# Sums on the DMA queues and a turn by DMA in an eight-core attention and expert kernel

**Trace summary.** How to read it: one execution, slowest core, us unless ns; L and a number is a source line. 1 busy time by engine, 2 the same in 40 slices (tenths; PEclk the granted TensorE clock), 3 DMA queues, 4 the chain that set the end, 5 groups by cost and what they waited for, 6 DMA issues and landing times.

```text
span 428.2 us, 10938 instructions; the slowest of 8 cores (425.3 to 428.2 us)
## 1 busy us (share of the span) xinstructions
PE 398.4 (93%) x2729; PEld 262.5 (61%) x2729; DVE 386.0 (90%) x1499; ACT 339.3 (79%) x1074; POOL 359.7 (84%) x572
## 2 busy tenths in 40 slices
PE   5998798799999999999999999999999999989982
PEld 4676576667766666666666666666665655544420
DVE  4369779999999999999999999999989999888877
ACT  3366755578889898888888889888888877977983
POOL 6457634749999899999998999998889888989984
PEclk9999989999999999999999999999999999999998
DMA  5522201000011111111111011000000000010011
GB/s 166 92 65 66 58 15 48 25 2 28 26 49 52 49 51 52 51 50 51 51 51 43 10 51 51 26 26 27 25 28 27 26 26 27 25 52 25 26 50 49
DMA packets 11185, 18.40 MB, mean 43 GB/s; under 512 B 1267, under 2 KB 3059, under 8 KB 11124
## 3 DMA queue, kind: packets, MB, share of 16 engines
q1 hardware_dynamic: 10980, 17.51, 13.4%
q10 hardware_dynamic: 144, 0.20, 0.2%
HBM read 9.31 MB, written 8.39 MB: 41 GB/s over the span
## 4 chain that ended last, share of the span: by engine, by line
PE 68%; DVE 11%; ACT 7%; issue 7%; POOL 6%; DVEq 0%; ACTq 0%; POOLq 0%
PE pq L466 10%; PE px L512 10%; PE px L514 9%; PE px L513 9%; PE t L378 8%; PE t L429 5%; DVE acc L1054 4%; ACT prod L654 3%; PE t L384 3%; POOL xn L753 2%; DVE st L903 1%; PE pk L415 1%; PE px L466 1%; PE pq L401 1%; PE pq L403 1%
## 5 line engine op out<-in xcount | busy, mean ns | idle before, releaser
L654 ACT ACTIVATE prod<-px,gate 128x128 f32<-128x128 f32 x512 | 148.6, 395 | 13.8 <-PE px L514 12.7
L1054 DVE SCALAR_TENSOR_TENSOR acc<-px,gate,acc 128x128 f32<-128x128 f32 x312 | 107.2, 343 | 1.8
L512 PE MATMUL px<-we_h,x2h 128*128 128x512 f16 x256 | 96.9, 379 | 5.4 <-DVE acc L1054 3.0
L514 PE MATMUL px<-we_h,x2l 128*128 128x512 f16 x256 | 97.0, 379 | 0.0
L513 PE MATMUL px<-we_l,x2h 128*128 128x512 f16 x256 | 97.0, 379 | 0.0
L805 POOL TENSOR_TENSOR prod<-prod 128x1280 f32<-128x1280 f32 (+1 forms) x31 | 86.2, 2780 | 4.7 <-ACT prod L654 4.7
L753 POOL TENSOR_SCALAR xn<-xa,nmean,rs 128x128 f32<-128x128 f32 x128 | 55.4, 448 | 20.9 <-ACT rs L608 20.9
L770 POOL TENSOR_SCALAR xn<-x,nmean,rs 128x128 f32<-128x128 f32 x128 | 55.4, 447 | 0.2 <-ACT rs L608 0.2
L466 PE MATMUL pq<-mix,qt 128*128 128x256 f32 x224 | 54.3, 385 | 0.0
L813 POOL TENSOR_TENSOR prod<-prod 128x640 f32<-128x640 f32 (+1 forms) x31 | 46.0, 1483 | 0.1
L1054 DVE SCALAR_TENSOR_TENSOR acc<-px,gate,x 128x128 f32<-128x128 f32 x104 | 36.1, 347 | 10.5 <-PE px L514 9.9
(11 more groups left out here) (169 smaller groups left out, 971.5 us busy)
## 6 DMA issues: line engine op xcount, KB each, us to landing
xa<-in_x SPq DMA_DIRECT2D x32, 256.0 KB, 2.7
out<-acc SPq DMA_DIRECT2D x31, 256.0 KB, 2.0
prod<-in_L_ffn_expert_w SPq DMA_DIRECT2D x1, 512.0 KB
out<-acc SPq DMA_DIRECT2D x2, 128.0 KB, 1.7
wq<-in_L_conv_w_qkv ACTq DMA_DIRECT2D x1, 192.0 KB, 3.6
wo<-in_L_conv_w_out SPq DMA_DIRECT2D x1, 64.0 KB, 4.6
bo<-in_L_conv_b_out SPq DMA_DIRECT2D x1, 64.0 KB, 6.1
ln_s<-in_L_conv_ln_scale SPq DMA_DIRECT2D x1, 64.0 KB, 9.3
```

Source lines behind the costliest of these rows:

```text
L512: mm(bank, hi, we_h[:, w], start=True, stop=False)
L514: mm(bank, lo, we_h[:, w], start=False, stop=True).then_inc(S["exps" if half else "expv"], 1)
L654: last = af(prod[:, m % 2, e, tile_of(t)], unit_bank(m, 2 * t + 1)[:, e * P:(e + 1) * P], ACT.Copy, scale=gate[:, m % 2, t, HALF + e:HALF ...
L1054: v.scalar_tensor_tensor(out=a, in0=unit_bank(m, 2 * t)[:, e * P:(e + 1) * P], scalar=gate[:, m % 2, t, e:e + 1], in1=x2[:, m % X2, tile_o ...
```

**Starting point.**

| what | value |
|---|---|
| time, median of 3 | 428.9 us |
| the profiled execution: its time, and the span of its slowest core | 429.99 us, 428.2 us |
| spans of the eight cores | 425.3 to 428.2 us |
| busy over the span: TensorE, VectorE, ScalarE, GpSimd | 93%, 90%, 79%, 84% |
| stage 40 to 80 us: TensorE, VectorE, ScalarE, GpSimd busy | 32.66, 34.83, 25.17, 21.97 of 40 us |
| stage 360 to 400 us: the same | 36.42, 35.30, 33.59, 36.83 of 40 us |
| granted TensorE clock, 160 to 320 us | 1.00 |
| load of a group, 256 KB, from issue to landing | 2.7 us |
| DMA engines' busy share, 160 to 320 us | 0.08 to 0.15 |

**Task.**

```python
# per image of 64 x 64 tokens, 128 channels, 4 heads of 32
xn = ln_c(x);  q, k, v = split(xn @ w_qkv)
q = softmax(q, over the 32 of a head) / sqrt(32);  k = softmax(k, over all 4096 tokens)
context = k.T @ v / 4096                       # 32 x 32 for each head
x = x + layernorm((q @ context) @ w_out + b_out) * ln_scale
# then for each token, 8 experts of 128 x 128, the best two of which count
xn = ln_t(x)
p = softmax(xn @ router_w + router_b);  top_p, top_i = top_k(p, 2);  top_p /= sum(top_p)
x = x + sum over the two of top_p * (xn @ expert_w[i] + expert_b[i])
```

**Patch.**

1. For groups 0 to 28 the three sums of `prod` (pairs, one, onto `acc`) are accumulating DMAs issued by GpSimd, inside SBUF. The sum of the pairs waits for nothing new; the second sum waits on GpSimd for the first to land, the last tile's addition and the third sum for the second. `prod` has three buffers and not two. The last two steps are one slot later (`sum3` and `y` 17, `store` 18), early in GpSimd's order.
2. From group 12 on ScalarE copies `xn1` by rows to float16, GpSimd subtracts the low half by rows, and one transposing DMA of SyncE turns both halves into `x1h` and `x1l`. TensorE's four turns and VectorE's subtraction go for these groups.

```diff
+SUMMED_BY_DMA = 29
+PR = 3
+FIRST_BY_DMA = 12
...
-    sum3=16, pairs=16, ysum=16, y=16, store=17, finish=15,
+    pairs=16, ysum=16, sum3=17, y=17, store=18, finish=15,
...
     "main": dict(
...
-        pool=("qn prepare xn1 xn2 gb pairs gc ysum gate sum3 y gap"),
+        pool=("qn prepare xn1 sum3 y xn2 gb gc pairs gate rlo1 ysum gap"),
...
     "drain": dict(
...
-        pool=("qn xn2 pairs gb ysum gc sum3 prepare gate y gap"),
+        pool=("qn sum3 y xn2 gb gc pairs prepare gate ysum gap"),
...
+        x1s = sb("x1s", [P, XH, 2, T * P], F16)
+        x1h, x1l = x1s[:, :, 0, :], x1s[:, :, 1, :]
+        rows1 = sb("rows1", [P, 2, 2, T * P], F16)
...
-        prod = sb("prod", [P, 2, HALF, (T + 1) * P])
+        prod = sb("prod", [P, PR, HALF, (T + 1) * P])
...
+        def by_dma(m):
+            return m >= FIRST_BY_DMA
...
+        def summed_by_dma(m):
+            return m < SUMMED_BY_DMA
...
                 if n < M:
                     load(n)
+                m = n - LAG["rlo1"]
+                if m < M and by_dma(m):
+                    sp.wait_ge(S["rlo1"], m - FIRST_BY_DMA + 1)
+                    at_least(sp, S["q"], m - XH + 1)
+                    at_least(sp, S["kt"], m - XH + 1)
+                    sp.dma_start_transpose(x1s[:, m % XH, :, :].rearrange("p s (t c) -> p (s t) c", t=T),
+                                           rows1[:, m % 2, :, :].rearrange("p s c -> p (s c)")).then_inc(x1_turned[m % 2], 16)
...
             def turn_x1(m):
+                if by_dma(m):
+                    return
...
             def project_q(m):
-                pe.wait_ge(S["hi1"], m + 1)
-                pe.wait_ge(S["lo1"], m + 1)
+                wait_x1(pe, m)
...
             def split1(m):
+                if by_dma(m):
+                    act.wait_ge(S["xn1"], m + 1)
+                    at_least(act, x1_turned[m % 2], turns_before(m))
+                    nc.scalar.copy(rows1[:, m % 2, 0, :].rearrange("p (t c) -> p t c", t=T), xn1[:, m % XN, :, 0:P]).then_inc(S["hi1"], 1)
+                    return
...
+            def split_rows1(m):
+                if not by_dma(m):
+                    return
+                pool.wait_ge(S["hi1"], m + 1)
+                gp.tensor_tensor(rows1[:, m % 2, 1, :].rearrange("p (t c) -> p t c", t=T), xn1[:, m % XN, :, 0:P],
+                                 rows1[:, m % 2, 0, :].rearrange("p (t c) -> p t c", t=T), ALU.subtract).then_inc(S["rlo1"], 1)
...
                 pool.wait_ge(S["prod"], m * T + T)
                 at_least(pool, S["prod3"], sum3_before(m + 1))
+                if summed_by_dma(m):
+                    gp.dma_start(prod[:, r, 0:2, groups], prod[:, r, 2:4, groups], accum_op=ALU.add).then_inc(pairs_in, 16)
+                    return
...
-                pool.wait_ge(S["pairs"], m + 1)
+                if summed_by_dma(m):
+                    pool.wait_ge(pairs_in, 16 * (m + 1))
+                    gp.dma_start(prod[:, r, 0, groups], prod[:, r, 1, groups], accum_op=ALU.add).then_inc(ysum_in, 16)
+                    return
...
                 pool.wait_ge(S["acc"], accs_before(m + 1))
                 at_least(pool, S["sum3"], sum3_before(m + 1))
-                pool.wait_ge(S["ysum"], m + 1)
-                gp.tensor_tensor(acc[:, m % 4, :], acc[:, m % 4, :], prod[:, m % 2, 0, 0:T * P], ALU.add).then_inc(S["y"], 1)
+                if summed_by_dma(m):
+                    pool.wait_ge(ysum_in, 16 * (m + 1))
+                    at_least(pool, y_in[m % 2], 16 * (m // 2))
+                    gp.dma_start(acc[:, m % 4, :], prod[:, m % PR, 0, 0:T * P], accum_op=ALU.add).then_inc(y_in[m % 2], 16)
+                    return
...
             def split1(m):
+                if by_dma(m):
+                    return
                 dve.wait_ge(S["hi1"], m + 1)
                 v.tensor_tensor(x1l[:, m % XH, :], t0[:, :], x1h[:, m % XH, :], ALU.subtract).then_inc(S["lo1"], 1)
```

More of the change, by code:

```diff
@@ L38 @@
 EARLY_O, EARLY_K, EARLY_C, EARLY_P = 4, 10, 7, 7
+SUMMED_BY_DMA = 29
+PR = 3
+FIRST_BY_DMA = 12
 WARM_UP = 8
 LAG = dict(
-    st1=0, xn1=1, x1t=1, hi1=1, lo1=1, q=8, kt=2, qmax=8, qsub=8, qexp=9, qsum=9, qr=9, qn=10, qt=10, qtc=10,
+    st1=0, xn1=1, x1t=1, hi1=1, lo1=1, rlo1=1, q=8, kt=2, qmax=8, qsub=8, qexp=9, qsum=9, qr=9, qn=10, qt=10, qtc=10,
     bound=2, kexp=3, shrink=3, ket=3, ke=3, ctx=3, csum=3, rk=3, cn=3, cturn=3, cnt=3, cv=3, cm=3, mixp=4, mix=4,
@@ L114 @@
         act=("qexp kexp qtc shrink hi1 cn hi2 lo2 cnt ke rlog nmean e2 prepare rexp"),
-        pool=("qn xn1 xn2 gap prepare"),
+        pool=("qn xn1 xn2 rlo1 gap prepare"),
         dve=("st1.0 x2.0 qmax x2.1 x2.2 rk x2.3 qsum st2.0 bound st1.1 st2.1 lo1 lo2 st3.0 st3.1 top qr cm topi qsub "
@@ L121 @@
         act=("kexp prepare qexp qtc e2p hi1 shrink hi2 lo2 cn ke cnt nmean rlog e2 rexp"),
-        pool=("qn xn1 xn2 gb prepare gc gate gap"),
+        pool=("qn xn1 xn2 gb prepare gc gate rlo1 gap"),
         dve=("x2.0 x2.1 cm x2.2 qsum bound x2.3 r2 st1.0 st2.0 st2.1 st1.1 lo1 qmax lo2 st3.0 rk st3.1 top qr qsub "
@@ L147 @@
         act=("prod.0 e2p hi2 prod.1 lo2 prod.2 rlog prepare nmean rexp prod3 prod.3 e2"),
-        pool=("xn2 pairs prepare gb ysum gc sum3 gate y gap"),
+        pool=("sum3 y xn2 pairs prepare gb gc gate ysum gap"),
         dve=("x2.0 weigh.0.0 weigh.0.1 weigh.0.2 weigh.0.3 weigh.1.0 weigh.1.1 weigh.1.2 x2.1 weigh.1.3 x2.2 x2.3 prepare "
@@ L203, in metaformer_kernel @@
         xn1 = sb("xn1", [P, XN, T, P + 1])
-        x1h, x1l = sb("x1h", [P, XH, T * P], F16), sb("x1l", [P, XH, T * P], F16)
+        x1s = sb("x1s", [P, XH, 2, T * P], F16)
+        x1h, x1l = x1s[:, :, 0, :], x1s[:, :, 1, :]
+        rows1 = sb("rows1", [P, 2, 2, T * P], F16)
         qmax, qsum = sb("qmax", [P, 2, T * HEADS]), sb("qsum", [P, 2, T * HEADS])
@@ L259, in metaformer_kernel @@
             foldm folded emaxed eturned etop ediag eall escaled ehigh esplit centred
-            st1 st2 st3 lnv rs nmean xn1 x1t hi1 lo1 q qmax qsub qexp qsum qr
+            st1 st2 st3 lnv rs nmean xn1 x1t hi1 lo1 rlo1 q qmax qsub qexp qsum qr
             kt bound shrink kexp ket ke ctx csum rk cn cturn cnt cv cm mixp mix
@@ L266, in metaformer_kernel @@
         y_out = [sem(f"s_y_out{r}") for r in range(4)]
+        pairs_in, ysum_in = sem("s_pairs_in"), sem("s_ysum_in")
+        y_in = [sem(f"s_y_in{r}") for r in range(2)]
+        x1_turned = [sem(f"s_x1_turned{r}") for r in range(2)]
         block = ctx.enter_context(nc.Block())
@@ L279, in half_of, with turns_before, wait_x1 @@
             return slice(h * (T // 2) * P, (h + 1) * (T // 2) * P)
+        def by_dma(m):
+            return m >= FIRST_BY_DMA
+        def turns_before(m):
+            return 16 * sum(g % 2 == m % 2 for g in range(FIRST_BY_DMA, m))
+        def wait_x1(eng, m):
+            if by_dma(m):
+                eng.wait_ge(x1_turned[m % 2], turns_before(m) + 16)
+            else:
+                eng.wait_ge(S["hi1"], m + 1)
+                eng.wait_ge(S["lo1"], m + 1)
         def stats_done(signal, n):
@@ L297, in accs_before, with wait_y @@
             return (T - 1) * HALF * m + HALF * sum(g < m for g in FOUR_ON_DVE)
+        def summed_by_dma(m):
+            return m < SUMMED_BY_DMA
+        def wait_y(eng, m):
+            if m < 0:
+                return
+            if summed_by_dma(m):
+                eng.wait_ge(y_in[m % 2], 16 * (m // 2 + 1))
+            else:
+                eng.wait_ge(S["y"], m - SUMMED_BY_DMA + 1)
         def sum3_before(m):
@@ L342, in _ @@
                     load(n)
+                m = n - LAG["rlo1"]
[5 more added lines that the diff above has]
+                                           rows1[:, m % 2, :, :].rearrange("p s c -> p (s c)")).then_inc(x1_turned[m % 2], 16)
                 m = n - LAG["store"]
                 if 0 <= m < M:
-                    sp.wait_ge(S["y"], m + 1)
+                    wait_y(sp, m)
                     if m < M - 1:
@@ L349, in _ @@
                         sp.dma_start(out_v[m][:, half_of(0)], acc[:, m % 4, half_of(0)]).then_inc(y_out[m % 4], 16)
-                        sp.wait_ge(S["y"], M + 1)
+                        wait_y(sp, M)
                         sp.dma_start(out_v[m][:, half_of(1)], acc[:, m % 4, half_of(1)]).then_inc(y_out[m % 4], 16)
@@ L650, in products @@
                 if t == 0:
-                    at_least(act, S["y"], m - 1)
+                    wait_y(act, m - PR)
                 act.wait_ge(S["exps"], m * T + t + 1)
                 for e in range(HALF):
-                    last = af(prod[:, m % 2, e, tile_of(t)], unit_bank(m, 2 * t + 1)[:, e * P:(e + 1) * P], ACT.Copy,
+                    last = af(prod[:, m % PR, e, tile_of(t)], unit_bank(m, 2 * t + 1)[:, e * P:(e + 1) * P], ACT.Copy,
                               scale=gate[:, m % 2, t, HALF + e:HALF + e + 1])
@@ L662, in products_last @@
                     act.wait_ge(S["expv"], m * T + T)
-                    at_least(act, S["y"], m - 1)
```

(48 more changed lines are left out.)

**After the run.** New time over old: 1.257, so slower.

The changed kernel takes 539.6 us against 429.6 us of the kernel before: ratio 1.257, 95% interval 1.251 to 1.264. One of the four runs of the kernel before fell into a slower state of the chip (468.6 us) and is left out of the ratio; the other three took 428.8 to 430.3 us. In the profiled execution the spans of the changed kernel's eight cores are 529.4 to 537.7 us. In no stage of the main and drain phases is any engine busy all the time.

What follows compares the result with a forecast made beforehand. TensorE was taken to bound the kernel between 160 and 300 us; 8 to 9 us from its shorter slot and perhaps 1 or 2 in the drain took 428.9 to about 419 us, with 8 chances in 10 for 409 to 442.

Steps and rivals of the forecast that it cites:

- The step that failed: the three issues and the wait of the second sum for the first go into the 4.4 us of a slot that the sums leave free on GpSimd, so that TensorE still sets the slot: On GpSimd, issues and wait were to fit into about 4.4 us freed a slot, leaving TensorE's slot at 11.08 us.
- TensorE sets the slot of the kernel before, at 11.52 us: Between 160 and 300 us TensorE was taken as the limit, busy for all 40 us, with 11.52 us a slot.
- The change frees 0.44 us of TensorE, 0.68 us of VectorE and 4.4 us of GpSimd in a slot: From group 12 on: one run of four turns, x1's low half, and GpSimd's sums less one subtraction leave the engines.
- The row subtraction, put at 1.27 us: GpSimd's added 128x512 subtraction in a slot, put at the 1.27 us of the equal shape.
- The strongest way to the other side, 446 us: First sum lands after some 6.8 us, about 2 covered; GpSimd's slot 12.5 us, 17 such slots; slower by over 2%: 0.28.
- the slot of 12.5 us: GpSimd's slot if the first sum lands late, with some tenths of issue for each DMA.
- A lighter GpSimd gives something in the drain: In the drain, less work on GpSimd may give 1 or 2 us more.
- Taking a turn from TensorE gives 8 to 9 us: In slots 13 to 32, some 18 to 20 limited by TensorE, one run of four turns less gives 8 to 9 us.

**Why the prediction was wrong.**

It forecast 419 us, with 409 to 442 as its range; 539.6 us were measured.

The main cause: GpSimd works in order, and the second accumulating DMA stands behind the landing of the first, ahead of everything that the next slot needs from GpSimd. It stood still there for 100.8 us in 29 waits. With every DMA kept but the second sum issued one slot later (and the steps behind it moved along, with more buffers), that wait was 2.6 us and the time fell from 539.6 to 460.3 us; GpSimd's waits for the second sum, 27.4 us, went with it. With x1 on TensorE the same edit brought 535.2 down to 443.7 us. The Trainium skill (DMA: Bandwidth & Descriptors, "Anatomy of one DMA") says that a DMA engine waits on no semaphore, and that such a wait happens on the issuing sequencer before dispatch; the trace agrees, as those 100.8 us are GpSimd's.

The rest of the loss came from two more orders, mended one after the other on top of the later second sum (the load one slot sooner, then `xn2` ahead of the last addition); the kernel with all three orders mended took 431.9 us.

- **The step that failed: the three issues and the wait of the second sum for the first go into the 4.4 us of a slot that the sums leave free on GpSimd, so that TensorE still sets the slot.** They did not fit. In two slots of the main phase the first sum and the start of the second lay 7.1 and 8.0 us apart, of which 2.2 us were covered by other work and 4.9 and 5.8 us were not; the three issues took another 1.9 us. That is 6.8 us and more against 4.4, and with it GpSimd's slot became 15.2 to 16.2 us, not 11.08.
- **TensorE sets the slot of the kernel before, at 11.52 us.** The trace of that kernel supports it: TensorE is busy for all 40 us of a stage. With the three orders mended it is busy for 39.62 of 40 us again.
- **The change frees 0.44 us of TensorE, 0.68 us of VectorE and 4.4 us of GpSimd in a slot.** The sums did leave GpSimd, but the three issues took 1.9 of the 4.4 us back. The row subtraction, put at 1.27 us, took 1.12 us in the kernel with only the turn by DMA, 1.4 us where it stands behind the issue of one DMA and 1.8 us behind two. The 0.44 us were read from the turn of another tile of the same shape (`ket`); the turn of x1 took 0.43 us, so the size holds.
- **The strongest way to the other side, 446 us.** Here the prediction itself reckoned with a first sum that lands after 6.8 us, of which 2 us are covered. The mechanism and the wait of 4.8 us were right for a slot of the main phase, yet they were given as the exception, although some 6.7 us of work (11.2 us of a slot before, less 4.5), 4.8 us of wait and three issues are more than the 11.08 us of TensorE. Three of its terms were too small. An issue takes 0.6 us, where the slot of 12.5 us leaves some 0.3 us for each. Apart from issues and waits GpSimd's slot held 7.7 us, not 6.7 (the slot of 15.2 us less 4.9 of this wait, 0.75 of other waits and 1.9 of issues). And the wait comes in all 29 groups whose sums go by DMA, through the drain too, not in 17 slots: 110 us over 29 are 3.8 us each.
- **A lighter GpSimd gives something in the drain.** In the changed kernel the opposite: at 440 to 480 us TensorE is busy for 28.87 of 40 us.
- **Not foreseen: two more orders.** With the second sum a slot later, 17.0 us (460.3 to 443.3) came back when the load was issued one slot sooner: SyncE's load of a group stood behind its wait for GpSimd's rows. Another 11.4 us (443.3 to 431.9) came back when GpSimd made `xn2` ahead of the last addition and the third sum. These two were measured only on top of the later second sum; in the changed kernel as it was, putting x1 back on TensorE gave only 4 us.
- **Taking a turn from TensorE gives 8 to 9 us.** Not reached. With the second sum a slot later, the kernel with x1 by DMA and the load ahead (443.3 us) and the one with x1 on TensorE (443.7 us) are equal. GpSimd's slot is 11.9 to 12.0 us in both; that it was the order of `xn2` which held it is shown for the first alone. With all three orders mended the slot is 11.35 us, 0.17 below that of before and not 0.44, and the whole kernel is 0.45% slower. In its trace the last `xn2` starts at 397.9 us, 2.5 us sooner than in the kernel before, but the end follows 32.6 us later and not 27.8: the tail took the gain back. In this tail GpSimd waits for landings of a first sum again, for 1.15 and 2.77 us. That these waits and the later last sum and store cause the longer tail is likely, but no run took it apart, nor what keeps the slot above 11.08 us.

The lower granted clock (0.91 to 0.96 in most stages after 80 us) is a companion of the waits, not a second cause that had to be mended: with the three orders mended it was 1.00 from 120 to 400 us, and nothing was done for it.

**What to carry to other kernels.**

Work moved from an engine to its DMA queue leaves the engine only if the engine does not wait for it, and here each issue still cost GpSimd 0.6 us. If a chain of dependent DMAs is issued by an engine that also computes, put each link a slot behind the last and pay in buffers. Before moving a step, write down for each queue in order what now stands behind its wait: here it was `xn2` on GpSimd, and the next load on SyncE.

**What the runs showed of the hardware that was not expected.**

- An accumulating DMA inside SBUF of 640 KB landed in 5.9 us and one of 320 KB in 3.7 us (medians of the changed kernel). With all three orders mended (431.9 us), where the DMA engines are busy for 0.75 to 1.00 of each stage from 120 to 400 us, the 640 KB took 7.4 us. The Trainium skill (DMA: Bandwidth & Descriptors, "Anatomy of one DMA") fits a DMA issued by GpSimd at 2.0 us plus its bytes at 436 GB/s; by that estimate 640 KB take 3.5 us, and the trace differs. That the accumulating is what takes longer is not shown: in the changed kernel 256 KB accumulated landed in 3.3 us, and a plain load of 256 KB in 3.5 us.
- The turn of 256 KB by DMA landed in 3.1 us where the sums were GpSimd's own, in 5.2 us in the changed kernel and in 6.2 us with all three orders mended. SyncE's issue of it takes 1.2 us in the first of these and 1.2 to 2.6 us in the changed kernel, against 0.4 us (median) for a load.
- GpSimd's instructions right behind the issue of a DMA show longer times: the 128x32 product that makes the gates 0.56 us behind one issue and 0.90 us behind two, against 0.23 us without. Groups by line and shape of the kernel with all three orders mended, 160 to 300 us, where both stand behind two issues:

```profile
L815 POOL TENSOR_TENSOR rows<-xn,rows 128x512 f16<-128x512 f32 x12 | 21.1, 1762 | 0.0
...
L856 POOL TENSOR_TENSOR gate<-oh,r 128x32 f32<-128x32 f32 x13 | 11.1, 851 | 0.0
```
